# Four-head attention: the order of tiles, scores, value rounds and rounds of ones on TensorE

### Which function is being tuned?

```python
scale = 1.0 / jnp.sqrt(jnp.float32(HD))            # HD = 32, HEADS = 4
scores = jnp.einsum('bhdn,bhdm->bhnm', q, k) * scale
attn = jax.nn.softmax(scores, axis=-1)
out = jnp.einsum('bhnm,bhdm->bhdn', attn, v)
```

### What does the change do?

Value round j moves from step 2j + 1 to step 2j + 2, the last one to the end of step 31; the round of ones r moves from step 4r + 6 to step 4r + 7. In each step the first tile, which stood ahead of the scores, goes behind them; tiles left over still follow the round. The two-head attention of the first layer (L0) keeps its order.

```diff
--- before.py
+++ after.py
@@ -357,9 +357,8 @@
                 def values(s):
                     return [VT[:, s + n, 2 * pair + i, :] for n in range(2) for i in range(2)]
 
-                def sums(ub, s):
-                    if s % 2 == 1:
-                        j = s // 2
+                def values_round(ub, j):
+                        s = 2 * j + 1
                         pe.wait_ge(L1.p_ready, ub * STEPS + (s + 3))
                         if j == 0:
                             pe.wait_ge(L1.o_free, ub + 1)
@@ -368,13 +367,19 @@
                         if j >= L1_SUMS:
                             last = over_keys(7, [ONES[:, 0:32]] * 4, two, False, j == STEPS // 2 - 1)
                         last.then_inc(L1.p_used, 1)
-                    elif s >= 6 and s % 4 == 2:
-                        r = (s - 6) // 4
+
+                def sums(ub, s):
+                    if s % 2 == 0 and s >= 2:
+                        values_round(ub, s // 2 - 1)
+                    elif s >= 7 and s % 4 == 3:
+                        r = (s - 7) // 4
                         pe.wait_ge(L1.p_summed, ub * L1_SUMS + (2 * r + 2))
                         if r == 0:
                             pe.wait_ge(L1.z_free, ub + 1)
                         two = halves(PSUMS[2 * r % 3]) + halves(PSUMS[(2 * r + 1) % 3])
                         over_keys(7, [ONES[:, 0:32]] * 4, two, r == 0, False).then_inc(L1.sum_used, 1)
+                    if s == STEPS - 1:
+                        values_round(ub, STEPS // 2 - 1)
                 return sums
 
             def unit(L, at, ua=None, a_tile=None, a_col=None, a_scores=None, ub=None, b_scores=None, b_col=None,
@@ -393,7 +398,8 @@
 
                 for s in range(STEPS):
                     planned = TILE_PLAN[s] if ua is not None else 0
-                    tiles(min(planned, 1))
+                    before = 1 if L is L0 else 0
+                    tiles(min(planned, before))
                     if ua is not None:
                         if s == STEPS - 2:
                             pe.wait_ge(L.shift_split, ua + 1)
@@ -410,10 +416,10 @@
                     if ub is not None and s + 1 < STEPS:
                         pe.wait_ge(L.p_ready, ub * STEPS + (s + 2))
                         b_scores(s + 1, b_col).then_inc(L.scored, 1)
-                    tiles(min(max(planned - 1, 0), 1))
+                    tiles(min(max(planned - before, 0), 1))
                     if ub is not None:
                         b_sums(ub, s)
-                    tiles(max(planned - 2, 0))
+                    tiles(max(planned - before - 1, 0))
 
             pe_at = [0]
             with pe.Fori(0, nb) as b:
```

### Where does the old version spend its time?

The page is one execution under the profiler, slowest core; times in us unless marked ns, Lnnn a source line. Parts: engine busy times, 40 slices in busy tenths (PEclk is TensorE's granted clock), DMA queues, the critical chain, the costliest instruction groups (busy, mean ns, idle before and its releaser), DMA issues.

```text
span 11703.6 us, 151199 instructions
## 1 busy us (share of the span) xinstructions
PE 8326.0 (71%) x39528; PEld 3039.3 (26%) x39528; DVE 7408.8 (63%) x12675; ACT 5440.6 (46%) x7132; POOL 3380.1 (29%) x1519
## 2 busy tenths in 40 slices
PE   9889984236988998424698899842369889984236
PEld 3222222133322222213332222221333222222133
DVE  5367756774537775677453777567745377757774
ACT  2335545762233554576223455457622345545762
POOL 4635440000463544000046354400004635440000
PEclk8989996567898999666789899965678889996667
DMA  0000000000000000000000000000000000000000
GB/s 21 11 12 1 1 1 0 0 1 0 15 11 12 1 1 1 0 0 1 0 15 12 11 1 1 1 1 0 1 3 12 13 10 1 1 1 1 0 1 8
DMA packets 20500, 54.21 MB, mean 5 GB/s; under 512 B 6304, under 2 KB 6304, under 8 KB 18592
## 3 DMA queue, kind: packets, MB, share of 16 engines
q1 hardware_dynamic: 10656, 33.14, 0.9%
q10 hardware_dynamic: 9216, 12.60, 0.5%
HBM read 12.16 MB, written 8.39 MB: 2 GB/s over the span
## 4 chain that ended last, share of the span: by engine, by line
PE 61%; DVE 14%; issue 13%; ACT 5%; POOL 3%; DVEq 2%; ACTq 2%; DMA 1%; POOLq 0%; SPq 0%; PEldq 0%
PE PS L322 17%; PE PS L343 9%; PE PS L351 6%; DVE SM L1027 5%; PE PS L592 4%; ACT ARENA L856 3%; PE PS L307 3%; PE PS L583 2%; POOL ARENA L967 2%; PE PS L308 2%; DVE ARENA L1289 2%; PE PS L314 1%; PE PS L315 1%; PE PS L403 1%; PE PS L690 1%
## 5 line engine op out<-in xcount | busy, mean ns | idle before, releaser
L1027 DVE TENSOR_REDUCE SM<-PS 128x1 f32<-128x512 f32 x5120 | 3397.8, 688 | 1564.6 <-PE PS L343 955.5
L715 ACT ACTIVATE ARENA<-PS 128x1024 f32<-128x1024 f32 x2560 | 2615.3, 1023 | 3242.6 <-PE PS L351 1946.1
L991 POOL TENSOR_TENSOR ARENA<-ARENA 128x1024 f32<-128x1024 f32 x896 | 2112.7, 2358 | 2379.1 <-ACT ARENA L715 1837.1
L343 PE MATMUL PS<-ARENA 96*128 96x512 f16 x4096 | 1607.7, 404 | 325.5 <-DVE SM L1027 250.1
L322 PE MATMUL PS<-ARENA 128*32 128x512 f32 (+1 forms) x10240 | 1662.4, 615 | 68.2 <-ACT ARENA L715 61.1
L573 PE MATMUL PS<-K,SM 128*1 128x1 f32 x32 | 3.0, 164 | 2011.2 <-DVE SM L1318 2011.2
L967 POOL TENSOR_TENSOR ARENA<-ARENA 128x1024 f32<-128x1024 f32 x480 | 1128.1, 2350 | 1044.4 <-ACT ARENA L715 1020.7
L1001 POOL COPY ARENA<-X 128x512 f32<-128x512 f32 x32 | 19.4, 613 | 4399.7 <-DVEq L269 4266.7
L351 PE MATMUL PS<-ARENA 98*128 (+1 forms) x4096 | 1242.8, 386 | 7.6 <-DVE ARENA L1042 3.5
L856 ACT ACTIVATE ARENA<-ARENA 128x1024 f16<-128x1024 f32 x864 | 979.3, 1135 | 258.6 <-DVE ARENA L1269 181.4
L343 PEld LDWEIGHTS PS<-ARENA 96*128 (+1 forms) x4096 | 376.1, 97 | 2163.5 <-issue 1786.4
(11 more groups left out here) (258 smaller groups left out, 9897.0 us busy)
## 6 DMA issues: line engine op xcount, KB each, us to landing
ARENA<-XIN SPq DMA_DIRECT2D x192, 64.0 KB, 2.1
ARENA<-XIN ACTq DMA_DIRECT2D x192, 64.0 KB, 2.1
XIN<-x_dram SPq DMA_DIRECT2D x4, 2048.0 KB, 12.9
out_dram<-X SPq DMA_DIRECT2D x4, 2048.0 KB, 8.1
W<-weights_dram SPq DMA_DIRECT2D x1, 2211.5 KB, 8.1
K<-consts_dram SPq DMA_DIRECT2D x1, 1472.0 KB, 11.2
```

The lines of the kernel that those rows point to most:

```text
L343: return mm(PS[:, t % 2, :], QS[h][0:96, bass.ds(col + r * BLK, BLK)], KS[h][0:96, chunk(m)], start=True, stop=True)
L715: go(P[s % 4].rearrange("p (i n) -> p i n", i=2), PS[:, 2 + 2 * (s % 2):4 + 2 * (s % 2), :], ACT.Exp, scale=scale).then_inc(L.p_ready, 1)
L991: nc.gpsimd.tensor_tensor(PSUMS[j % 3], P[2 * j % 4], P[(2 * j + 1) % 4], ALU.add).then_inc(L1.p_summed, 1)
L1027: v.tensor_reduce(MX[:, t // 8, t % 8:t % 8 + 1], PS[:, t % 2, :], AX.X, ALU.max).then_inc(L.tile_free, 1)
```

### How long did it take before?

| | |
|---|---|
| time, median of 3 | 11712.85 us (11711.97 to 11724.69) |
| the profiled execution's own time, its span | 11705.15 us, 11703.6 us |
| granted TensorE clock over the span | 0.827 |
| busy over the span | PE 71%, DVE 63%, ACT 46%, POOL 29% |
| 1100 to 1300 us, inside the four-head attention | PE 185.58 us, DVE 145.83, ACT 102.28, POOL 100.56, granted clock 0.99 |
| L1027 reduction of one tile, in 900 to 1500 us | 687 ns |
| L715 exponential of one step, in 900 to 1500 us | 1023 ns |

### What was predicted before the run?

It took TensorE as the fullest engine, with VectorE's tile reductions also a limit. Ends and gains summed to plus 1.3 us a unit, about 80 us over 60 units, discounted to 65: 11,778 us, range 11,705 to 11,845.

### Faster or slower?

Change in run time: +0.73%.

The changed kernel took 11798.3 us (median of 4 runs, 11790.29 to 11822.89) against 11716.42 us before (11711.97 to 11724.69): 1.0073 of the time, 95% interval 1.0055 to 1.009, so about 82 us slower. The prediction, 11,778 us in a range of 11,705 to 11,845 us, had the direction and most of the size.

The account below looks back on a forecast made before the run.

Parts of the forecast that it names:

- The steady part: Middle of a four-head attention unit: both orders form the same ring with the same work per step, so nothing is gained.
- The end, plus 1.4 us a unit: Unit's end: step 29 has scores alone, TensorE stands idle after the last tile, 1.76 us of rounds follow later; plus 1.4 us.
- The start, plus 0.9: Unit's start: two steps without a round stand together and the first value round moves a step on; about plus 0.9 us.
- less 0.5 for one three-tile step without a round fewer: Counted among the gains per unit: one fewer step with three tiles and no round, 0.5 us.
- the 35.7 us: TensorE's idle time for VectorE's tile reductions before the change, given as over nine unit ends; tiles have two PSUM banks.
- The vanished waits, minus 0.5: Gains per unit: 0.3 us of waits for ScalarE, whose exponentials are needed later, and 0.2 us before the first round.
- its 80 us to 65: Plus 1.3 us a unit over 60 units makes about 80 us slower, which the prediction discounted to 65.
- The other side, 11,655 us: Strongest counter-case: ends overlap better than drawn, vanished waits win 1 us a unit; faster by over 0.2% got chance 0.14.

### Why was the prediction right?

**The cause.** The change made the kernel 82 us slower (1.0073, interval 1.0055 to 1.009) mainly because step 29 of each unit lost its value round and round of ones, and TensorE then waits for the shift that VectorE makes of the last tile's maximum: 21.8 us in the 15 overlapped units of a batch, a wait that the kernel before had in none of them. With the rounds of steps 29 to 31 alone put back this wait was gone and the kernel took 11736.7 us instead of 11798.3. The wait needs the second part of the change too, which puts the unit's last tile behind the value round of step 28: with that tile alone ahead of the scores again, or all tiles, it was 0.35 us a unit instead of 1.45. The next largest term is at the unit's start, where the tiles behind the scores reach VectorE later.

**The steady part gains and loses nothing: right.** The prediction wrote both orders as a ring (tile, scores, tile, round, tile, scores, and again) and found the same ring. The 20 steps from tile 17 to tile 61 take 39.61 us before the change and 39.34 after it, the mean of 60 units: a gain of 0.27 us, a small one. With all rounds put back and only the tiles behind the scores the kernel took 11730.8 us (1.001, interval 1.0 to 1.002); with only the end's rounds put back, 11736.7, 6 us apart.

**The end, plus 1.4 us a unit: right.** The forecast had TensorE stand idle from the last tile's scores until the shift is done, with the rounds following later. The changed kernel's wait for the shift is 1.45 us a unit. The four batches have 15 such units each; sixty times 1.45 make 87 us, and the wait grew by 86.9 us over the whole kernel.

**The start, plus 0.9, less 0.5 for one three-tile step without a round fewer: the first term right, the second mis-sized.** The tiles' wait for VectorE grew from 56.6 to 68.4 us a batch, 0.79 us a unit where 0.4 was forecast. By the number of the tile, it grew by 0.87 us a unit over the first 16 tiles, and over all others it fell by 0.09, not by 0.5. The forecast also read the 35.7 us that the kernel before waited for tiles as lying at nine unit ends; they lie all along the units, with 0.21 us of 3.77 at the last four tiles. The reason for the start was half seen. It is less that two steps without a round stand together than that the tiles stand behind the scores there: VectorE gets its first tile 0.44 us later, and only one tile is ahead of the first value round, so it idles 0.70 us across it. With all rounds as changed and the tiles ahead of the scores the wait was 55.5 us a batch, less than before the change, and of the 0.87 us at the first 16 tiles 0.58 were gone.

**The vanished waits, minus 0.5: mis-sized.** In the overlapped units all waits but those for tiles, shift and jump went from 2.6 to 1.8 us a batch, 0.05 us a unit: there was next to nothing to win. The forecast counted the weight loads' waits for ScalarE as loss, but only 0.2 us a batch of TensorE's own idle time ahead of the rounds was owed to ScalarE.

**Not foreseen.** The idle time at the jump that closes each pair of units fell from 11.7 to 7.5 us a batch, 0.28 us a unit; one change between fp16 and fp32 matmuls less saves an estimated 0.2 us a unit; and each batch's last unit, which has no tiles, lost 3.0 us, as its rounds no longer wait for fresh exponentials. The terms then are 1.45, 0.79, minus 0.05, 0.28 and 0.2: 1.7 us a unit. Measured were 1.63 against 1.3 forecast, 24.5 us a batch, less 3.0 of the last unit, times four: 86 us. That the forecast came so near is in part luck: two gains that it counted too high, 0.4 and 0.45 us a unit, were largely made up for by gains that it did not see, 0.28, 0.2 and 0.2 (the last unit's 3.0 over fifteen). The forecast discounted its 80 us to 65 with no row behind it; its own sum was within 6 us of the measured time.

**The other side, 11,655 us, did not come.** It wanted 1 us a unit from vanished waits, and they gave 0.05. But there is time to be had by another way: rounds a step later with the tiles left ahead of the scores took 11681.1 us, 0.9971 of the kernel before (0.9959 to 0.9982). Its tiles' wait is 55.5 us a batch, its jumps 7.7, its shift 0.35 us a unit. The change as made gives this away by the place of its tiles, 117 us.

### What carries over to other kernels?

In a software pipeline compare two orders as rings first; what is left is at the ends of the ring, and there each chain that another engine runs alone (here last tile, maximum, shift) must keep work behind which to hide. Count what stands between its trigger and its first user: 2.6 us of matmuls covered it here, 0.8 us did not. When a round is moved a step later, leave the tiles that feed the other engine ahead of it: with the rounds a step later their place made 117 us here, with the rounds where they were some 13.

### What did the runs show of the hardware?

- TensorE idles when the loop over pairs of units jumps back: 1.93 us between the last round of ones and the next matmul in the kernel before (at 1058.14 us), 1.62 us in the changed kernel (at 1070.80). Over the first batch it was 11.7, 13.0 and 12.3 us where two rounds stood together ahead of the jump, and 7.5 to 8.1 us where three did, at the end of step 31. That more queued work hides more of the jump fits these numbers; it was not tried by itself.
- Idle times well under 2 us can cost clock as well. With two steps without a round before the shift, the shift's transposes took up to 3.6 us at a granted clock of 0.50 (1.2 GHz) instead of 1.91, in 10 of the first batch's 15 overlapped units; the median of one was 392 ns. With one such step, and about the same wait (1.47 against 1.34 us), they stayed at 272 in all 15.
